# Four of layer 1's nine native steps computed as split products, with squares in PSUM and the lower halves dealt anew to VectorE and GpSimd

## What was changed

The full square of layer 0 is written over its PSUM slot instead of SBUF, and the lower half of every layer-0 step is now formed by VectorE from that slot; a fill waits for that subtraction before it uses the slot again. In the tiles 3 to 31 four of the nine F events become split steps (V three times, W once): ScalarE rounds the product to a high half, GpSimd (V) or VectorE (W) subtracts to get the low half, and TensorE makes three fp32r products per chunk with split weights, instead of one native float32 product. The last chunk's low half goes from VectorE to GpSimd and covers all rows. Layer 0's rest comes first in a tile instead of last. The order of the events in a tile, the leads, the numbers of buffers and the places of the reductions over dimensions are changed with it. The diff leaves out the bookkeeping of semaphores, the buffers, the splitting of the weights in the setup, the places of the reductions and where gathers go.

```diff
-TILE_EVENTS = "FF0F0H0RFFTFFFF"
-FIRST_EVENTS = "FFZFZHZRFFTFFFF"
+
+TILE_EVENTS = "FVR0F0V0HTVFWFF"
+FIRST_EVENTS = "FFR0F0F0HTFFFFF"
 FIRST_TILES = 3
 TOWER_AT = {1: (12, "M"), 2: (8, "N")}
-AHEAD = {"F": 0, "H": 0, "0": 1, "Z": 1, "R": 1, "T": 2}
-LAYER0, LAYER1, SPLITS, TOWER = "0ZR", "FH", "0ZRH", "MNY"
-HEAD_EVENTS = [("T", 0)] + [("Z", 0)] * 2 + [("T", 1), ("Z", 0), ("R", 0)] + [("-", None)] * 3
+AHEAD = {"F": 0, "H": 0, "V": 0, "W": 0, "0": 1, "R": 1, "T": 2}
+LAYER0, LAYER1, SPLIT1, WHOLE, TOWER = "0R", "FHVW", "HVW", "0HVW", "MNY"
+HEAD_EVENTS = [("T", 0), ("R", 0), ("0", 0), ("0", 0), ("T", 1), ("0", 0)] + [("-", None)] * 3
 TAIL_EVENTS = [("-", None)] * 6 + [(k, BLOCKS - 1) for k in TOWER]
 
 RING = 4
 XRING = 2
 XSEL = 2
 SLOTS = 2
-NSPLIT = 5
-NSQ = 4
-NPROD = 8
+NSPLIT = 9
+NLOW = 8
+NPROD = 10
 FILL_LEAD = 3
 MULT_LEAD = 4
 ACT_LEAD = 2
+ROUND_LEAD = 3
 LOW_LEAD = 1
-LOW_LAG = 2
+LOWP_LEAD = 2
+LAG0 = 3
+LAG1 = 2
...
-            def low0(e, i):
-                pool.wait_ge(squared, through("steps0", e, i))
-                pool.tensor_tensor(zl[:, half(e), :], squares[:, sq(e), :], zh[:, half(e), :].bitcast(F32),
+            def low1(e, i):
+                was = user_before(e, "whole", NLOW)
+                if was is not None:
+                    wait_split(pool, was, i)
+                pool.wait_ge(rounded, through("rounds", e, i))
+                pool.tensor_tensor(zl[:, lo(e), :], products[:, prod(e), :], zh[:, half(e), :].bitcast(F32),
                                    ALU.subtract).then_inc(low_p, 1)
 
+            def low_last(e, i):
+                was = user_before(e, "whole", NLOW)
+                if was is not None:
+                    wait_split(pool, was, i)
+                pool.wait_ge(rounded, through("rounds", e, i))
+                pool.tensor_tensor(zl[:, lo(e), 0:COLS], products[:, prod(e), COLS:WIDE],
+                                   zh[:, half(e), 0:COLS].bitcast(F32), ALU.subtract).then_inc(low_p, 1)
...
-                if kind_of(e + LOW_LEAD) == "0":
-                    low0(e + LOW_LEAD, i)
+                if kind_of(e + LOWP_LEAD) == "H":
+                    low_last(e + LOWP_LEAD, i)
+                if kind_of(e + LOWP_LEAD) == "V":
+                    low1(e + LOWP_LEAD, i)
...
             def low0(e, i):
+                was = user_before(e, "whole", NLOW)
+                if was is not None:
+                    wait_split(dve, was, i)
                 dve.wait_ge(squared, through("steps0", e, i))
-                dve.tensor_tensor(zl[:, half(e), :], squares[:, sq(e), :], zh[:, half(e), :].bitcast(F32),
-                                  ALU.subtract).then_inc(low_v, 1)
+                dve.tensor_tensor(zl[:, lo(e), :], slot_of(e).rearrange("p a b -> p (a b)"),
+                                  zh[:, half(e), :].bitcast(F32), ALU.subtract).then_inc(low_v, 1)
 
             def low_rest(e, i):
                 dve.wait_ge(squared, through("steps0", e, i))
                 to = zh[REST_AT[2]:ROWS_R, half(e), 0:COLS]
-                dve.tensor_tensor(to, squares[REST_AT[2]:ROWS_R, sq(e), 0:COLS], to.bitcast(F32),
+                dve.tensor_tensor(to, slot_of(e)[REST_AT[2]:ROWS_R, 0, :], to.bitcast(F32),
                                   ALU.subtract).then_inc(low_v, 1)
 
             def low1(e, i):
+                was = user_before(e, "whole", NLOW)
+                if was is not None:
+                    wait_split(dve, was, i)
                 dve.wait_ge(rounded, through("rounds", e, i))
-                to = zh[NEXT:P, half(e), 0:COLS]
-                dve.tensor_tensor(to, products[NEXT:P, prod(e), COLS:WIDE], to.bitcast(F32),
+                dve.tensor_tensor(zl[:, lo(e), :], products[:, prod(e), :], zh[:, half(e), :].bitcast(F32),
                                   ALU.subtract).then_inc(low_v, 1)
...
             def slots_of(e, i):
                 b, at = place_of(e)
-                if kind_of(e + MULT_LEAD) in tuple(LAYER1):
-                    multiply(e + MULT_LEAD, i)
-                if kind_of(e + LOW_LEAD) == "Z":
+                if kind_of(e + LOW_LEAD) == "0":
                     low0(e + LOW_LEAD, i)
                 if kind_of(e + LOW_LEAD) == "R":
                     low_rest(e + LOW_LEAD, i)
-                if kind_of(e + LOW_LEAD) == "H":
+                if kind_of(e + LOW_LEAD) == "W":
                     low1(e + LOW_LEAD, i)
+                if kind_of(e + MULT_LEAD) in tuple(LAYER1):
+                    multiply(e + MULT_LEAD, i)
...
             def square(e, i):
                 act.wait_ge(filled, through("fills", e, i))
-                was = user_before(e, "steps0", NSQ)
-                if was is not None:
-                    wait_low(act, was, i)
-                if upto["splits"][e] > NSPLIT:
-                    act.wait_ge(split_done, through("splits", e, i) - NSPLIT)
+                wait_halves(act, e, i)
                 r, n = (ROWS_R, 1) if events[e][0] == "R" else (P, PAIR)
                 src = slot_of(e)[0:r, 0:n, :].rearrange("p a b -> p (a b)")
-                act.activation(squares[0:r, sq(e), 0:n * COLS], src, ACT.Square)
-                act.activation(zh[0:r, half(e), 0:n * COLS], src, ACT.Square).then_inc(squared, 1)
+                act.activation(zh[0:r, half(e), 0:n * COLS], src, ACT.Square).then_inc(high0_ready, 1)
+                act.activation(src, src, ACT.Square).then_inc(squared, 1)
+
+            def round_high(e, i):
+                act.wait_ge(multiplied, through("steps1", e, i))
+                wait_halves(act, e, i)
+                act.copy(zh[:, half(e), :], products[:, prod(e), :]).then_inc(rounded, 1)
...
-                if kind_of(e + ACT_LEAD) == "H":
-                    round_last(e + ACT_LEAD, i)
+                if kind_of(e + ROUND_LEAD) == "H":
+                    round_last(e + ROUND_LEAD, i)
+                if kind_of(e + ROUND_LEAD) in ("V", "W"):
+                    round_high(e + ROUND_LEAD, i)
...
-                        pe.wait_ge(squared, through("steps0", was, i))
+                        wait_low(pe, was, i)
...
             def high0(e, i):
                 _, tile, c = events[e]
-                wait_acc(e, i)
-                pe.wait_ge(squared, through("steps0", e, i))
+                pe.wait_ge(high0_ready, through("steps0", e, i))
                 for n in range(PAIR):
                     for w in (w0h, w0l):
                         pe.matmul(acc[tile % 2], w[:, c + n, :], zh[:, half(e), n * COLS:(n + 1) * COLS],
-                                  start=(opens(e) and n == 0 and w is w0h), stop=False)
+                                  start=False, stop=False)
 
             def low0(e, i):
                 _, tile, c = events[e]
                 wait_low(pe, e, i)
                 for n in range(PAIR):
-                    ins = pe.matmul(acc[tile % 2], w0h[:, c + n, :], zl[:, half(e), n * COLS:(n + 1) * COLS],
-                                    start=False, stop=False)
-                ins.then_inc(split_done, 1)
+                    ins = pe.matmul(acc[tile % 2], w0h[:, c + n, :], zl[:, lo(e), n * COLS:(n + 1) * COLS],
+                                    start=False, stop=(closes(e) and n == PAIR - 1))
+                ins.then_inc(split0_done, 1)
 
             def rest0(e, i):
 
+                _, tile, c = events[e]
+                wait_acc(e, i)
+                wait_low(pe, e, i)
+                pe.matmul(acc[tile % 2], w0h[0:ROWS_R, c, :], zh[0:ROWS_R, half(e), 0:COLS],
+                          start=True, stop=False).then_inc(split0_done, 1)
+
+            def last1(e, i):
+
+                tile = events[e][1]
+                wait_low(pe, e, i)
+                pe.matmul(acc[tile % 2], w1x[:, 0, :], zh[:, half(e), 0:COLS], start=False, stop=False)
+                pe.matmul(acc[tile % 2], w1x[:, 1, :], zl[:, lo(e), 0:COLS], start=False,
+                          stop=False).then_inc(split1_done, 1)
+
+            def high1(e, i):
+                _, tile, c = events[e]
+                pe.wait_ge(rounded, through("rounds", e, i))
+                for n in range(PAIR):
+                    for w in (w1h, w1l):
+                        pe.matmul(acc[tile % 2], w[:, split_chunks.index(c), n, :],
+                                  zh[:, half(e), n * COLS:(n + 1) * COLS], start=False, stop=False)
+
+            def low1(e, i):
                 _, tile, c = events[e]
                 wait_low(pe, e, i)
-                pe.matmul(acc[tile % 2], w0h[0:ROWS_R, c, :], zh[0:ROWS_R, half(e), 0:COLS],
-                          start=False, stop=True).then_inc(split_done, 1)
-
-            def last1(e, i):
-
-                tile = events[e][1]
-                wait_low(pe, e, i)
-                for n in range(2):
-                    ins = pe.matmul(acc[tile % 2], w1x[:, n, :], zh[:, half(e), 0:COLS], start=False, stop=False)
-                ins.then_inc(split_done, 1)
+                for n in range(PAIR):
```

(126 more changed lines are left out.)

## The computation

```python
e = jnp.stack([tbl_0[ids[:, 0]], ..., tbl_38[ids[:, 38]]], axis=1)   # 1024 x 39 x 16
z0 = einsum('bid,bjd->bdij', e, e).reshape(B, D, 39 * 39)
cur0 = relu(einsum('bdk,kl->bld', z0, W0))                            # 128 maps
next_h, direct0 = split(cur0, 2, axis=1)                              # 64 and 64
z1 = einsum('bid,bjd->bdij', e, next_h).reshape(B, D, 39 * 64)
cur1 = relu(einsum('bdk,kl->bld', z1, W1))
z = sum(concatenate([direct0, cur1], axis=1), axis=-1)
h = concatenate([z, dense_ctx], axis=1)
y = relu(relu(h @ W_top1 + b_top1) @ W_top2 + b_top2) @ W_top3
```

## Where the time went without the edit

| what | value |
|---|---|
| device time, median of 3 (lowest to highest) | 852.92 us (852.73 to 854.11) |
| the profiled execution: its own time, its span | 852.34 us, 850.5 us |
| TensorE matmuls: busy, share of the span | 786.7 us, 92% |
| VectorE: busy, share | 631.0 us, 74% |
| ScalarE: busy, share | 356.5 us, 42% |
| GpSimd: busy, share | 513.1 us, 60% |
| GpSimd's 84 subtractions of layer 0: busy, mean | 200.3 us, 2385 ns |
| share of the chain that ended last on TensorE | 92% |

### Profiler output for the unedited kernel

One profiled execution on the slowest core, in us unless ns is written; L12 is line 12 of the kernel. 1 busy time (PEld: TensorE's weight loads), 2 busy tenths in 40 slices (PEclk: granted clock), 3 DMA queues, 4 the chain that ended last, 5 costly groups with the idle time before them and its releaser, 6 DMA issues.

```text
span 850.5 us, 9141 instructions
## 1 busy us (share of the span) xinstructions
PE 786.7 (92%) x2546; PEld 442.3 (52%) x2546; DVE 631.0 (74%) x512; ACT 356.5 (42%) x539; POOL 513.1 (60%) x400
## 2 busy tenths in 40 slices
PE   1028999999999999999999999999999999999997
PEld 1015555555655555555655555555655555555554
DVE  3017788886887789886987788877887889876683
ACT  0026444444545444445544444454544444444411
POOL 6767724777767756787567766777567763333210
PEclk9559999999999999999999999999999999999999
DMA  6019988998899988898799978998888977998771
GB/s 195 7 34 258 248 239 221 224 237 203 203 238 229 245 202 215 226 233 206 213 239 234 237 190 216 226 236 228 213 230 206 246 208 207 224 232 225 239 196 35
DMA packets 70926, 177.41 MB, mean 209 GB/s; under 512 B 22542, under 2 KB 27918, under 8 KB 70775
## 3 DMA queue, kind: packets, MB, share of 16 engines
q1 hardware_dynamic: 60919, 174.57, 77.4%
q0 software_dynamic: 9984, 2.58, 4.4%
HBM read 174.43 MB, written 2.63 MB: 208 GB/s over the span
## 4 chain that ended last, share of the span: by engine, by line
PE 92%; POOL 4%; issue 2%; ACT 1%; DMA 0%; DVE 0%; ACTq 0%; DVEq 0%
PE psum L759 61%; PE psum L769 10%; PE psum L741 6%; PE psum L776 5%; POOL rows L427 4%; PE psum L716 2%; PE psum L734 2%; PE psum L792 2%; PE psum L724 2%; PE psum L784 1%; PE psum L688 1%; DMA rows<-tbl_dram,ids_now 0%; ACT squares L613 0%; ACT zh L614 0%; DMA ids_now<-ids_dram 0%
## 5 line engine op out<-in xcount | busy, mean ns | idle before, releaser
L759 PE MATMUL psum<-products,w 128*128 128x512 f32 x1216 | 550.9, 592 | 2.1 <-DVE products L499 2.1
L499 DVE TENSOR_TENSOR products<-products,psum 128x1024 f32<-128x1024 f32 x320 | 376.5, 1217 | 26.0 <-DMA products<-x_dram 20.3
L427 POOL DMA_INDIRECT rows<-tbl_dram,ids_now x312 | 312.6, 1002 | 111.7 <-issue 88.1
L759 PEld LDWEIGHTS psum<-products,w 128*128 128x128 f32 x1216 | 230.0, 189 | 228.4 <-issue 201.4
L432 POOL TENSOR_TENSOR zl<-squares,zh 128x1024 fp32r<-128x1024 f32 x84 | 200.3, 2385 | 185.3 <-ACT zh L614 185.0
L613 ACT ACTIVATE squares<-psum 128x1024 f32<-128x1024 f32 (+1 forms) x128 | 117.3, 917 | 85.0 <-PE psum L741 84.5
L516 DVE TENSOR_TENSOR zh<-products,zh 64x512 fp32r<-64x512 f32 x32 | 72.4, 2263 | 85.5 <-ACT zh L620 85.3
L614 ACT ACTIVATE zh<-psum 128x1024 fp32r<-128x1024 f32 (+1 forms) x128 | 117.1, 915 | 0.0
L741 PE MATMUL psum<-xsel,sel 104*128 104x512 f32 (+1 forms) x224 | 111.2, 567 | 1.9 <-DVE xsel L489 1.9
L638 ACT ACTIVATE maps<-psum 128x512 f32<-128x512 f32 x32 | 19.1, 597 | 179.7 <-PE psum L759 169.4
L769 PE MATMUL psum<-zh,w0h 128*128 128x512 f32 x192 | 81.6, 425 | 0.4 <-ACT zh L614 0.4
(11 more groups left out here) (48 smaller groups left out, 339.1 us busy)
## 6 DMA issues: line engine op xcount, KB each, us to landing
products<-x_dram SPq DMA_DIRECT2D x320, 256.0 KB, 4.8
products<-x_dram SPq DMA_DIRECT2D x640, 128.0 KB, 5.0
rows<-tbl_dram,ids_now POOLq DMA_INDIRECT x312
x_dram<-xrows SPq DMA_DIRECT2D x32, 80.0 KB
w<-w_dram SPq DMA_DIRECT2D x1, 1280.0 KB, 10.6
top<-top_dram SPq DMA_DIRECT2D x2, 512.0 KB, 10.5
squares<-w0a_dram SPq DMA_DIRECT2D x1, 448.0 KB, 3.3
products<-w0b_dram SPq DMA_DIRECT2D x1, 448.0 KB, 4.0
```

Of the source, the lines that this page charges most:

```text
L427: pool.indirect_dma_start(rows[:, f * DIM:(f + 1) * DIM], None, tables[f], bass.IndirectOffsetOnAxis(ap=ids_now[:, f:f + 1], axis=0)).then ...
L499: dve.tensor_tensor(to, to, hid[:, tile % 2:tile % 2 + 1, :].to_broadcast([P, PAIR, COLS]), ALU.mult).then_inc(multiplied, 1)
L759: ins = pe.matmul(acc[tile % 2], w1[:, c + n, :], products[:, prod(e), n * COLS:(n + 1) * COLS], start=(opens(e) and n == 0), stop=(closes ...
```

## A guess before measuring

The prediction took TensorE's instruction issue time as the bound: 39 us less on its products gave 814 us, and 9 us allowed for waits made 823 us, between 808 and 844 (faster at 0.87).

## On the chip

The kernel now needs 12.7% more time.

The changed kernel takes 962.77 us (median; 955.95 to 963.63) against 852.83 us of the kernel before: a ratio of 1.127, with a 95% interval of 1.122 to 1.133. It is slower by 110 us, where 30 us less was forecast.

The account below looks back on a forecast made before the run.

Parts of the forecast that it names:

- The price of the products: TensorE, layer 1: 0.43 us per native record; an event of two chunks 1.72 us native, 1.38 us as split step.
- the sum by these prices: Whole kernel: 116 events at 0.34 us give 39 us less on TensorE, 814 us before any waits.
- the allowance of 9 us for waits of TensorE: Whole kernel: 9 us given back as TensorE waits, for a fuller VectorE and PSUM slots freed later.
- VectorE's busy time: VectorE, whole kernel: 631 us become about 660 to 690 us, near nine tenths of the steady part.
- the longer turn of a PSUM slot: Layer 0: slots come free only after VectorE's subtraction; in the slower case this adds 1 us to every layer-0 step.
- The rival of the forecast: VectorE becomes the pacer; TensorE waits of some 50 us outweigh the gain, about 863 us; slower at 0.09.
- The subtraction with two inputs in SBUF: VectorE's 29 low halves of layer 1 (fourth split step): perhaps 1.2 to 2.3 us each.
- The last chunk's subtraction: Last chunk's low half, which VectorE loses: 72 us in all; 2.26 us was the time shown beside GpSimd's work.

## Afterwards

### Why the prediction was wrong

**The main cause** is a ring between the queues of two engines that were both far from full. In VectorE's order the change put the low half of a layer-0 step ahead of a multiply, and in ScalarE's order the rounding of that multiply's product, three events ahead, before the squares of the next layer-0 step. Each engine takes its instructions in order, so the next square waited for the rounding, the rounding for the multiply, the multiply for the low half, and the low half for the square before: laps of 5.39 and 4.94 us where the trace was followed, for steps that TensorE does in 3.10 and 2.85 us when the ring is open. TensorE ran out of work in them, about 78 us of recorded pauses, and its granted clock was at the 1.2 GHz level for some 72 us in the profiled execution, mostly right behind pairs of such pauses, where the kernel before had 5 us. With the multiply put ahead of the low half, and nothing else changed, the kernel took 850.0 us in place of 962.8; with the rounding one event later, 855.2 us; with only the last chunk's rounding later, which opens one of the two laps, 901.8 us. That is the cause shown from three sides, and in steps.

The Trainium skill, on the page "PSUM — Partial Sum Buffer", section "Engine vs sequencer instructions", says that the queues of ScalarE, VectorE and GpSimd are strict FIFO; the trace agrees: a square whose input was ready near 406.5 us began at 410.35 us, after the rounding ahead of it, which had waited for its multiply until 409.3 us.

**The price of the products was right.** A split event was priced 0.34 us below a native one, 39 us over 116 events, and the sum by these prices was 814 us. A tile without the tower and with one pause of some 0.5 us, in the kernel with the multiply first and fewer gathers, takes 22.0 us (456.29 to 478.31 us of its span), where such a tile of the kernel before took 23.3 us (433.49 to 456.75 us); by the forecast's prices, 0.43 us for each of 22 native records and 0.23 us for each of 52 fp32r records, with 0.44 us of transposes, it is 21.9 us. The sum lost its gain elsewhere.

**The step that failed** was the allowance of 9 us for waits of TensorE. It stood on VectorE's busy time and on the longer turn of a PSUM slot, which ask whether there is room, and not on the order of instructions, which asks what stands in front of what; ScalarE's rounding has no term in the forecast at all. Where 9 us was allowed, the change lost about 149 us (110 measured and the 39 not gained); the ring has 113 of these, and 36 were left without it. Of the 36, about 10 come with the gathers on GpSimd, in whose queue they stand between the low halves: with 26 of each later block's 39 gathers left out the time went from 850.0 to 840.2 us. The other 26 or so return in every block, which takes 95.3 us where the prices give 91.9. The waits recorded there name ScalarE's rounding and VectorE's low halves, that of the fourth split step most; no run took these apart, so that part is read and not shown.

**The rival of the forecast** was VectorE as the pacer, with 863 us. The direction was right and the mechanism wrong. VectorE's work came to 641 us, below the 660 to 690 us forecast, and it stood idle 236 us before layer 0's low halves; with the same work in another order the kernel was 113 us faster. The longer turn of the PSUM slot, which the forecast also named, isn't it either: TensorE's layer-0 fills waited 3 us in all and those of the transposes and the tower 9 us for VectorE's low halves, and the faster order releases the slot later. The subtraction with two inputs in SBUF, feared at up to 2.3 us, took 1.22 us; why such a subtraction showed 2.26 us before is told in the last section.

**The fourth split step**, the part that gives the change its name, does not make the slowdown: with it undone, the kernel still took 957.2 us. Whether it gains or loses once the ring is open was not tried.

**Busy time misled.** TensorE's busy time rose from 787 to 803 us although its work, by the prices, fell by 39 us: time at the slow clock counts as busy, and so does the modelled end of a record before a pause. With the ring open it was 765 us. The Trainium skill, on the page "Perfetto Trace Analysis", section "Identifying the Most-Contended Engine", says that the matmul busy share is not a good measure of how close a kernel is to its roofline. The traces here agree, in that busy time rose while the work fell.

### What to carry to other kernels

When a change moves an instruction in an in-order queue, write down for each of the two engines involved what stands ahead of it, and follow the waits round: if they come back to the same engine, add up one lap and compare it with the time that the pacing engine needs between the same two steps. Here a lap took about 5 us and TensorE needed about 3. Shares of busy time don't show this; two engines at 67% and 49% held a third one up. To open the lap it was enough here to put one instruction on the other side of its neighbour, at VectorE or at ScalarE alike.

### What the runs showed of the hardware

In the stretch followed, pauses of 1.4 and 1.9 us, some 5 us apart, came before a fall of TensorE's granted clock from 1.00 to 0.57 over the four us that followed. Such a pair does not decide it: in the kernel after, the clock fell right behind 18 of 21 pairs, and in the kernel with three split steps behind 7 of 21, with pauses of the same lengths. In the kernel with one lap left, which has no such pairs, some 24 us were still at the lower level.

A pause can also cost more than the idle time recorded for it, in one measured here 1.24 us against 0.69, since the modelled end of the record before it covers part.

VectorE's 12 x 512 subtraction took 0.69 us in all 32 cases with one input in PSUM. In the kernel before, with both inputs in SBUF, its mean was 1.82 us, and that mean mixes two cases: 0.7 us in 11 of 32, and 1.8 to 2.5 us in 21, each of which had begun inside one of GpSimd's subtractions and ended about 0.55 us after it:

```profile
175.66 2.39 POOL L432 TENSOR_TENSOR zl<-squares,zh 128x1024 fp32r<-128x1024 f32 x1
176.10 2.52 DVE L510 TENSOR_TENSOR zh<-squares,zh 12x512 fp32r<-12x512 f32 x1
```

The last chunk's subtraction, whose 2.26 us the forecast took for a price, is the same: 0.69 us in 4 cases outside GpSimd's subtractions, about 2.5 us in the 28 begun inside one. So a VectorE subtraction with both inputs in SBUF waited for GpSimd's here, and one with an input in PSUM did not (21 of the 32 in the kernel after ran beside one of GpSimd's, at 0.69 us). The fourth split step's low half has both inputs in SBUF and took 1.22 us; none of its 29 ran beside one of GpSimd's.
